# A graph attention stage: a second mask from adjacency xor mask takes the place of the adjacency operand in half of the source tiles

**Trace summary.** How to read it: one execution, slowest core, us unless ns; L and a number is a source line. 1 busy time by engine, 2 the same in 40 slices (tenths; PEclk the granted TensorE clock), 3 DMA queues, 4 the chain that set the end, 5 groups by cost and what they waited for, 6 DMA issues and landing times. The chain is left out here.

```text
span 2460.6 us, 40051 instructions
## 1 busy us (share of the span) xinstructions
PE 2060.6 (84%) x16165; PEld 1815.5 (74%) x16165; DVE 1309.9 (53%) x1672; ACT 1023.2 (42%) x1034; POOL 587.2 (24%) x380
## 2 busy tenths in 40 slices
PE   5686999999997844999975789747999999999990
PEld 4576999999997624999964678616888888888880
DVE  2658777787782943777759512243334334333324
ACT  4227867656640222555531113125345345335320
POOL 3354564465460113000016430050000000000005
PEclk7688999999998976999987899978999999999995
DMA  7609101100002026777746532137243333334307
GB/s 273 231 0 353 71 36 37 36 19 37 36 2 79 13 85 225 246 251 249 255 173 220 179 115 73 40 135 262 78 137 135 107 119 126 121 103 141 107 18 222
DMA packets 143803, 316.37 MB, mean 129 GB/s; under 512 B 10367, under 2 KB 34047, under 8 KB 139568
## 3 DMA queue, kind: packets, MB, share of 16 engines
q1 hardware_dynamic: 132800, 282.36, 32.6%
q0 software_dynamic: 10880, 32.20, 4.3%
HBM read 243.40 MB, written 74.58 MB: 129 GB/s over the span
## 5 line engine op out<-in xcount | busy, mean ns | idle before, releaser
L660 PE MATMUL attn_acc<-attn_m_parts,attn_mask 128*128 128x198 bf16 x4096 | 551.7, 253 | 47.0 <-DVE attn_mask L614 25.1
L664 PE MATMUL attn_acc<-attn_a_parts,gat_adj 128*128 128x99 bf16 x4096 | 551.2, 212 | 0.0
L660 PEld LDWEIGHTS attn_acc<-attn_m_parts,attn_mask 128*128 128x128 fp8e4 x4096 | 405.4, 99 | 50.6 <-issue 48.9
L574 ACT ACTIVATE attn_mask<-attn_s_row,gat_big_s 128x2048 fp8e4<-128x2048 f32 x192 | 364.9, 1988 | 159.2 <-PE attn_acc L660 141.7
L664 PEld LDWEIGHTS attn_acc<-attn_a_parts,gat_adj 128*128 128x128 fp8e4 x4096 | 408.8, 100 | 0.0
L1659 DVE TENSOR_TENSOR moe_w_lo<-moe_raw,moe_w_hi 128x2048 fp32r<-128x2048 f32 x64 | 146.7, 2293 | 233.6 <-ACT moe_w_hi L1616 233.6
L1616 ACT CAST moe_w_hi<-moe_raw 128x2048 fp32r<-128x2048 f32 x64 | 122.2, 1909 | 221.9 <-PE moe_y_ps L1587 192.8
L318 PE MATMUL moe_h_ps<-moe_x_hi,moe_w_hi 128*128 128x512 f32 x512 | 199.5, 390 | 1.6 <-DVE moe_x_lo L1664 1.6
L1587 PE MATMUL moe_y_ps<-moe_w_hi,moe_h_hi 128*128 128x512 f32 x512 | 200.1, 391 | 0.0
L1587 PE MATMUL moe_y_ps<-moe_w_hi,moe_h_lo 128*128 128x512 f32 x512 | 199.5, 390 | 0.0
L1587 PE MATMUL moe_y_ps<-moe_w_lo,moe_h_hi 128*128 128x512 f32 x512 | 199.4, 390 | 0.0
(11 more groups left out here) (283 smaller groups left out, 4431.2 us busy)
## 6 DMA issues: line engine op xcount, KB each, us to landing
moe_raw<-in_L_ffn_W_dram SPq DMA_DIRECT2D x64, 1024.0 KB, 5.3
moe_wg<-in_L_ffn_w_gate_dram SPq DMA_DIRECT2D x23, 768.0 KB, 6.0
moe_wu<-in_L_ffn_w_up_dram SPq DMA_DIRECT2D x23, 768.0 KB, 7.7
moe_wd<-in_L_ffn_w_down_dram SPq DMA_DIRECT2D x23, 768.0 KB, 9.1
adj_a<-in_adj_dram SPq DMA_DIRECT2D x16, 1024.0 KB, 4.9
attn_s_row<-s_rows SPq DMA_DIRECT2D x16, 1024.0 KB, 4.8
sym_a<-in_adj_dram SPq DMA_DIRECT2D x32, 512.0 KB, 4.2
sent<-all_zeros SPq DMA_DIRECT2D x1, 11776.0 KB, 38.3
```

The costliest lines, as they stand in the source:

```text
L574: act.activation(mask[u][:, j, :], s1_row[:, u, :], ACT.Sigmoid, bias=big_s2[:, j, h:h + 1], scale=BIG, saturate=False).then_inc(stepped, 1)
L660: mm = pe.matmul(o, mask[u][:, j, cols], m_parts[:, u, j].rearrange("p s c -> p (s c)"), start=(j == 0 and b % 2 == 0), stop=(j == NT - 1) ...
L664: mm = pe.matmul(o.rearrange("p (s c) -> p s c", s=3)[:, :, C1:2 * C1], adj8[:, j, cols], a_parts[:, u, j], start=False, stop=(j == NT - 1 ...
```

**Old kernel.**

| | us |
|---|---|
| median of three runs | 2463.58 (2462.46 to 2466.11) |
| the profiled execution | 2462.2 |
| its span, first to last instruction | 2460.6 |
| the attention's matmuls, first to last start | 203.1 to 779.7 |
| busy in the span: PE, DVE, ACT, POOL | 2060.6, 1309.9, 1023.2, 587.2 |

**Reference program.**

```
seq = (x @ W_seq).reshape(N, H, DH)                 # N = 2048, H = 16, DH = 32
score1, score2 = seq . a1, seq . a2                 # one number per node and head
scores = leaky_relu(score1[i] + score2[j], 0.2)     # i: target, j: source
scores = scores + (1 - adj) * -65500                # adj: 0 or 1
hidden[i] = softmax_j(scores) @ seq                 # per head
```

**Change tried.**

`adj8` is kept as minus one and zero (`isob` is negated and the adjacency subtracted from it). In 8-bit floats minus one has the sign bit and the bits of one, so mask and adjacency gives one as before, and adjacency xor that result gives minus one where there is an edge but no mask, and minus zero, which counts as nothing, where there are both. In quarters 1 and 3 (`SPLIT`) DVE makes this second mask, `below`, behind the and. There PE runs the mask with the 99 ea columns and `below` with the 99 eb columns. In quarters 0 and 2 the pair stays at 198 and 99 columns, with the minus now in the adjacency, so that no negated parts are needed: `prepare` loses the copy into `a_parts` and the negation, and ends with a subtraction in place and a cast. DVE compares three tiles per head instead of four (7, 11, 15), ACT makes thirteen instead of twelve. `combine` subtracts in place of adding. A tile is told free by the second matmul of a pair, the last tile of a head by the end of its half. The Sigmoid's bias gets 64 added, which settles ties.

```diff
+    COMPARED = (7, 11, 15)
+    SPLIT = (1, 3)
-                    pool.tensor_tensor(adj8[:, t, :], adjT[:, t, :], isob[:], ALU.add, saturate=False).then_inc(filled_p, 1)
+                    pool.tensor_tensor(adj8[:, t, :], isob[:], adjT[:, t, :], ALU.subtract, saturate=False).then_inc(filled_p, 1)
-                dve.tensor_scalar(big_s2[:], s2[:], BIG, None, ALU.mult).then_inc(ch_s, 1)
+                dve.tensor_scalar(big_s2[:], s2[:], BIG, TIE, ALU.mult, ALU.add).then_inc(ch_s, 1)
-            ch.link(ch.eng.tensor_tensor(mp[:, :, 2, :], rest[:], mp[:, :, 1, :], ALU.subtract))
-            ch.link(ch.eng.tensor_copy(a_parts[:, b], mp[:, :, :, C1:2 * C1]))
-            ch.link(ch.eng.tensor_scalar(mp[:, :, :, C1:2 * C1], a_parts[:, b], -1.0, None, ALU.mult))
+            ch.link(ch.eng.tensor_tensor(vals[:], vals[:], parts[:, b, :, :, 1, :], ALU.subtract))
+            ch.link(ch.eng.tensor_copy(parts[:, b, :, :, 2, :], vals[:]))
                     dve.tensor_tensor(four, four, at, ALU.bitwise_and).then_inc(masked, 1)
+                    if q in SPLIT:
+                        s = SPLIT.index(q)
+                        rest = below[u][:, 4 * s:4 * s + 4, :].rearrange("p t n -> p (t n)").bitcast(I32)
+                        dve.wait_ge(masked, NQ * h + q + 1)
+                        dve.tensor_tensor(rest, at, four, ALU.bitwise_xor).then_inc(flipped, 1)
+                                if q in SPLIT:
+                                    pe.wait_ge(flipped, len(SPLIT) * h + SPLIT.index(q) + 1)
-                                mm = pe.matmul(o, mask[u][:, j, cols], m_parts[:, u, j].rearrange("p s c -> p (s c)"),
-                                               start=(j == 0 and b % 2 == 0), stop=(j == NT - 1), skip_group_check=True)
-                                mm = pe.matmul(o.rearrange("p (s c) -> p s c", s=3)[:, :, C1:2 * C1],
-                                               adj8[:, j, cols], a_parts[:, u, j],
-                                               start=False, stop=(j == NT - 1), skip_group_check=True)
+                                if q in SPLIT:
+                                    first, second = 3 * C1, below[u][:, 4 * SPLIT.index(q) + j % 4, cols]
+                                else:
+                                    first, second = 6 * C1, adj8[:, j, cols]
+                                pe.matmul(o[:, 0:first], mask[u][:, j, cols], both[:, 0:first],
+                                          start=(j == 0 and b % 2 == 0), stop=(j == NT - 1), skip_group_check=True)
+                                mm = pe.matmul(o[:, 3 * C1:6 * C1], second, both[:, 3 * C1:6 * C1],
+                                               start=False, stop=(j == NT - 1), skip_group_check=True)
```

More of the change, by code:

```diff
@@ L36 @@
 BIG = 1e30
+TIE = 64.0
 FAR = 1.0e6
@@ L280, in step @@
                         f = NT - FILL + v // 4 + t // 4
-                        dve.tensor_tensor(adj8[:, f, :], adjT[:, f, :], isob[:], ALU.add, saturate=False).then_inc(filled_v, 1)
+                        dve.tensor_tensor(adj8[:, f, :], isob[:], adjT[:, f, :], ALU.subtract, saturate=False).then_inc(filled_v, 1)
                 norm(0, 0)
@@ L506, in attention, with compares, steps, until_used @@
     NQ = NT // 4
-    SIG = 3
-    W4 = N // 4
+    COMPARED = (7, 11, 15)
+    SPLIT = (1, 3)
+    NC_ = len(COMPARED)
+    NA = NT - NC_
+    def compares(last):
+        return sum(j <= last for j in COMPARED)
+    def steps(last):
+        return last + 1 - compares(last)
+    def until_used(eng, h, j):
+        if h >= 2 and j < NT - 1:
+            eng.wait_ge(mask_used, (h - 2) * (NT - 1) + j + 1)
+        elif h >= 2:
+            eng.wait_ge(half_done, START + 2 * (h - 1))
     with ExitStack() as st:
@@ L512, in attention @@
         mask = [c.sb(f"mask{u}", [P, NT, N], FP8) for u in range(2)]
[L513 to L516, removed]
+        below = [c.sb(f"below{u}", [P, 4 * len(SPLIT), N], FP8) for u in range(2)]
+        vals = c.sb("vals", [P, NT, 2, C1])
+        parts = c.sb("parts", [P, 2, NT, 2, 3, C1], BF16)
         sums = c.sb("sums", [P, HB, 2 * C1])
@@ L526, in attention @@
         passed_p, passed_t = c.sem("passed_pool"), c.sem("passed_pe")
[L528 removed]
+        LINKS = 9
         def prepare(ch, h, b):
[L532 removed]
             for w, e in ((0, ea), (1, eb)):
                 f = e[:, :, bass.ds(h, 1)]
[L535 removed]
+                ch.eng.tensor_tensor(vals[:, :, w, 0:DH], seq[:, :, bass.ds(h * DH, DH)],
                                      f.to_broadcast([P, NT, DH]), ALU.mult).then_inc(ch.sem, 1)
[L537 removed]
+                ch.eng.tensor_copy(vals[:, :, w, DH:C1], f).then_inc(ch.sem, 1)
             ch.n += 4
             ch.hold()
[L540 to L543, removed]
[L544 to L546 removed]
+            ch.link(ch.eng.tensor_copy(parts[:, b, :, :, 0, :], vals[:]))
+            ch.link(ch.eng.tensor_tensor(vals[:], vals[:], parts[:, b, :, :, 0, :], ALU.subtract))
+            ch.link(ch.eng.tensor_copy(parts[:, b, :, :, 1, :], vals[:]))
+            ch.link(ch.eng.tensor_tensor(vals[:], vals[:], parts[:, b, :, :, 1, :], ALU.subtract))
+            ch.link(ch.eng.tensor_copy(parts[:, b, :, :, 2, :], vals[:]))
         with nc.Block() as block:
@@ L558, in _ @@
                 for h in range(2, H):
[L559 to L560 removed]
+                    sp.wait_ge(stepped, (h - 1) * NA)
+                    sp.wait_ge(compared, (h - 1) * NC_)
                     sp.dma_start(s1_row[:, h % 2, :], s1_rows[h:h + 1, :].to_broadcast([P, N])).then_inc(rows_in[h % 2], 16)
@@ L604, in masks @@
                         dve.wait_ge(rows_in[u], 16 * (h // 2 + 1))
-                    for j in range(4 * q + SIG, 4 * q + 4):
-                        if h >= 2:
-                            dve.wait_ge(mask_used, (h - 2) * NT + j + 1)
+                    for j in COMPARED:
+                        if j // 4 != q:
+                            continue
+                        until_used(dve, h, j)
                         dve.tensor_scalar(mask[u][:, j, :], s1_row[:, u, :], ns2[:, j, h:h + 1], None,
                                           ALU.is_gt, saturate=False).then_inc(compared, 1)
-                    dve.wait_ge(compared, (h * NQ + q + 1) * (4 - SIG))
-                    dve.wait_ge(stepped, (h * NQ + q + 1) * SIG)
+                    if compares(4 * q + 3):
+                        dve.wait_ge(compared, h * NC_ + compares(4 * q + 3))
+                    dve.wait_ge(stepped, h * NA + steps(4 * q + 3))
                     four = mask[u][:, 4 * q:4 * q + 4, :].rearrange("p t n -> p (t n)").bitcast(I32)
@@ L618, in combine @@
                     dve.wait_ge(half_done, START + n + 1)
-                    dve.tensor_reduce(sums[:], acc[half][:, :, 0:6 * C1].rearrange("p b (s c) -> p b c s", s=3),
+                    dve.tensor_reduce(sums[:].rearrange("p b (w c) -> p b w c", w=2),
+                                      acc[half][:, :, 0:6 * C1].rearrange("p b (w s c) -> p b w c s", w=2, s=3),
                                       AX.X, ALU.add).then_inc(acc_free, 1)
@@ L623, in combine @@
                     ch.link(dve.tensor_tensor(num[:], sums[:, :, C1:2 * C1], gh.to_broadcast([P, HB, C1]), ALU.mult))
-                    ch.link(dve.tensor_tensor(num[:], num[:], sums[:, :, 0:C1], ALU.add))
+                    ch.link(dve.tensor_tensor(num[:], sums[:, :, 0:C1], num[:], ALU.subtract))
                     ch.link(dve.reciprocal(inv[:], num[:, :, DH:C1]))
@@ L658, in _ @@
                                 o = acc[half][:, b, 0:6 * C1]
-                                mm = pe.matmul(o, mask[u][:, j, cols], m_parts[:, u, j].rearrange("p s c -> p (s c)"),
-                                               start=(j == 0 and b % 2 == 0), stop=(j == NT - 1), skip_group_check=True)
-                                if half == 1 and b == HB - 1:
+                                if q in SPLIT:
[6 more added lines that the diff above has]
+                                               start=False, stop=(j == NT - 1), skip_group_check=True)
+                                if half == 1 and b == HB - 1 and j < NT - 1:
                                     mm.then_inc(mask_used, 1)
-                                mm = pe.matmul(o.rearrange("p (s c) -> p s c", s=3)[:, :, C1:2 * C1],
-                                               adj8[:, j, cols], a_parts[:, u, j],
-                                               start=False, stop=(j == NT - 1), skip_group_check=True)
                         mm.then_inc(half_done, 1)
```

14 lines of the change are left out of this document (8 added, 6 removed).

**Predicted.** PE (TensorE) was taken to set the attention's pace. Columns 85.4, less 5.7 (first head) and 2 (third head), gave 77.7 us off the profiled 2462.2: 2384.5, as a median 2386 us; range 2366 to 2432.

**Outcome.** Change in run time: -2.9%.

The changed kernel takes 2391.32 us in the median (2389.54 to 2393.24) against 2463.02 of the kernel before in the same comparison: 71.7 us less, a ratio of 0.971 (95% interval 0.9693 to 0.9727). The forecast was 2386, with 2366 to 2432 as its range. The direction and the size are those of the forecast; 5 us are missing, and the engine on which the forecast hung, VectorE, turned out to be full.

What follows compares the result with a forecast made beforehand.

Steps and rivals of the forecast that it cites:

- the engine on which the forecast hung, VectorE: Attention masks: VectorE needs 28.9 us per head (24.4 to 31.3) against PE's 30.7, so 1.8 us to spare.
- The columns: PE's split quarters: 2048 pairs each 41.7 ns shorter, 85.4 us gained (79 to 89).
- The rival of short matmuls: Split quarters: 99-column matmuls can't follow that fast; middle pace 2425 to 2459 us, chance 0.05; no gain or loss, 0.08.
- The first head: Attention's start: PE waits for masks, 3 us late, and 2.7 us of column gain is lost; -5.7 us (-3 to -9).
- The third head: Its score row lands late, so the last masks come after PE needs them: -2 us (0 to -5).
- The sum: Whole kernel: 85.4 - 5.7 - 2 = 77.7 us gained, giving a median of 2386 us.
- The sign I named for a correct step: In the changed profile, DVE waits for PE in most heads, by 1 to 2 us per head.
- The first rival: Attention: VectorE becomes the bound at some 33 us per head; about 2416 us, up to 2432; chance 0.14.
- Exclusion: Attention: VectorE and POOL block each other for whole instructions, 36.2 or 32.6 us per head; 2414 to 2463 us, chance 0.03.

Runs made afterwards that it cites:

- experiment 1: Changed kernel with all its masks, but TensorE multiplies split quarters with the old 198 and 99 columns, second mask unused: 2468.57 us, 1.0016 of the kernel before.
- experiment 5: Changed kernel without GpSimd's preparing of values from the third head on (wrong values, time alone), TensorE's loop kept: 2391.35 us, one run.
- experiment 11: Changed kernel, TensorE's loop kept, with two tiles per head compared on VectorE in place of three: 2392.79 us.
- experiment 2: Changed kernel with the xor of each split quarter run twice, a wait between: 2455.01 us, 63.7 more than the changed kernel.
- experiment 7: Changed kernel with four tiles per head compared on VectorE (3, 7, 11, 15), twelve on ScalarE: 2408.13 us, 16.8 more than the changed kernel.

**Why the prediction was right, and where a term was off.**

*The columns.* Forecast 85.4 us. In the steady heads an unsplit quarter of a half takes 4.15 us where it took 4.19, a split one 2.90; there are 64 of each, 64 x (0.04 + 1.29) = 85.1 us. This term held, and experiment 1 shows that nothing else gains by itself. The rival of short matmuls fell: 45.3 ns per matmul, sustained over a whole quarter, each with its load. The rule of the Trainium skill's page "TensorE: Matmul & The Clock Gate", section "Back-to-back issue gap" (some 81 ns at 128 columns), is not what this trace shows.

*The first head.* Forecast -5.7 us, measured -9.5: PE began 1.7 us later, as worked out, and its first head ended at 246.8 us, 4.1 later than in the kernel before, where the columns alone would have made it 5.3 shorter. Most of the 3.8 us that I missed is a step that the prediction left out. For quarter 3 it went from ACT's thirteenth tile (219.5) straight to the "and" and the xor, 224.5 to 225. But DVE compares tile 15 itself, behind the "and" of quarter 2 and beside POOL:

```profile
219.47 3.15 DVE L619 TENSOR_SCALAR attn_mask<-attn_s_row,gat_ns 128x2048 fp8e4<-128x2048 f32 x1
222.66 3.06 DVE L626 TENSOR_TENSOR attn_mask<-attn_mask,gat_adj 128x2048 int32<-128x2048 int32 x1
225.75 2.29 DVE L631 TENSOR_TENSOR attn_below<-gat_adj,attn_mask 128x2048 int32<-128x2048 int32 x1
228.19 0.20 PE L687 MATMUL attn_acc<-attn_parts,attn_mask 128*128 128x99 bf16 x1 [2.72 <-DVE attn_below L631]
```

So PE went on at 228.19, 3.2 to 3.7 us later than forecast. The clock adds 1.6 us: behind this wait PE fell to 1.2 GHz, and the quarter took 4.13 us in place of 2.90, the next one 4.48 in place of 4.15. Against both stands about 1 us that the prediction had rounded up (3 us late, where its own steps gave 2).

```profile
219.30:222.80 3.50, 3.10 (x26) 2.95 (x27) 3.47 (x3) 3.50 (x2) 3.33 (x2) 0.51 1.06 412
222.80:229.60 6.80, 4.08 (x73) 3.91 (x71) 6.76 (x3) 6.80 (x5) 0.78 (x1) 1.00 1.05 409
229.60:233.00 3.40, 3.40 (x43) 3.35 (x40) 2.24 (x3) 3.40 (x3) 0.00 (x0) 0.50 1.05 402
```

The earlier fall, from 219.3 us on, cost nothing, as PE had to wait for `below` until 228.19 in any case. A fall behind such a wait is not certain: in the kernels of experiments 5 and 11 PE waited 2.6 us before the same quarter, and it took 2.90 us.

*The third head.* Forecast -2 us for masks that come late. They came in time; instead the first turn cost 1 us more than before, since the low clock behind it lasted longer (6.8 us against 3.4). The six later turns, with the low clock behind them, cost 0.3 us more each than in the kernel before, 2 us in all. What makes a turn longer stays open.

*The sum.* 85.1 - 9.5 - 1 - 2 = 72.6 us; the attention's last matmul starts at 707.2 us, 72.5 before the old 779.7. The rest of the kernel, which the change doesn't touch, took 3.5 us longer in this one profiled execution, so its span fell by 69.0; the medians differ by 71.7. What those 3.5 us are stays open; over all the kernels of this record that rest takes 1681 to 1690 us.

*VectorE.* This is the step that was mis-sized. Its own work I put at 24.4 us per head; experiment 5 shows 24.0 busy, 24.6 with its gaps. For POOL's work beside it I took 4.5 us, and it is 6.2: DVE needs 30.8 us per head, near the bad end of my bounds (31.3), and not 28.9, so of the 1.8 us to spare nothing was there. I scaled the old cost by POOL's busy time. That cost was itself too low: 28.0 us is DVE's busy time without its gaps, 21.1 has the gaps in it, and on one basis POOL cost DVE 7.4 us and not 6.9. POOL's busy time I took as 11.8 us, and it is 15.6, because POOL is held up by DVE as well. And DVE, later than before, has its small operations beside POOL in one half of each head. The sign I named for a correct step, DVE waiting 1 to 2 us per head, did not show. That the time came out all the same is luck in this step: PE with its turns needs the same 61.6 us for two heads, and the lag costs nothing while the masks come 4 us early. The first rival had the bound right, and it had come all the way up: what more DVE needed was lost time at once, as experiments 2 and 7 show.

*Exclusion.* The rival to which I gave the smallest chance has the mechanism, and I misread. That DVE and POOL shut each other out for whole instructions, as the Trainium skill's page "SBUF — State Buffer", section "SBUF: two separate sides", has it, is what these traces show. In the kernel before, the "and" at 571.83 did not run beside POOL; two of POOL's instructions stand around it:

```profile
570.88 1.84 POOL L543 CAST attn_m_parts<-attn_rest 128x1056 bf16<-128x1056 f32 x1 [0.17 <-POOL attn_rest L542]
571.83 3.04 DVE L614 TENSOR_TENSOR attn_mask<-attn_mask,gat_adj 128x2048 int32<-128x2048 int32 x1
572.90 3.87 POOL L544 TENSOR_TENSOR attn_m_parts<-attn_rest,attn_m_parts 128x1056 bf16<-128x1056 f32 x1 [0.19 <-POOL attn_m_parts L543]
```

The "and" ends 2.15 us after the cast does, and alone it takes 2.29; POOL's subtraction ends 1.90 us after the "and", and its shortest in this trace takes 2.05. A record's length thus has in it the wait for the other engine. In the changed kernel it is the same: L641 and L642, 0.43 us each alone, end 0.29 us behind POOL's subtraction and 0.28 behind its cast.

```profile
441.40 2.12 POOL L554 TENSOR_TENSOR attn_vals<-attn_vals,attn_parts 128x1056 f32<-128x1056 f32 x1 [0.19 <-POOL attn_parts L553]
441.63 2.18 DVE L641 TENSOR_TENSOR attn_num<-attn_sums,gat_g 128x264 f32<-128x264 f32 x1
443.69 1.10 POOL L555 CAST attn_parts<-attn_vals 128x1056 bf16<-128x1056 f32 x1 [0.17 <-POOL attn_vals L554]
443.85 1.22 DVE L642 TENSOR_TENSOR attn_num<-attn_sums,attn_num 128x264 f32<-128x264 f32 x1
```

Between 285 and 640 us 70 of DVE's 218 instructions and 38 of POOL's 103 are more than 0.1 us longer than the shortest of their kind (same operation and shape). Every one of them ends by that shortest length, less 0.13 to 0.19 us, after the end of an instruction of the other engine. DVE's sum out of PSUM (1.79 to 1.81 us) and its reciprocal (0.20) are not held up. What was wrong in the rival is its price: POOL's 11.8 us hold its own waiting. The shortest of its nine instructions add up to 10.1 us, and by the rival's sum 24.4 + 10.1 - 3.6 = 30.9 us per head (an estimate from these records); 30.8 was measured.

**What to carry to other kernels.**

When a change gives work from the bounding engine to another, sum that other engine's work as it is beside its neighbours, not alone: here 24.6 us were 30.8, and the whole reserve was gone. Before sharing out such a cost in proportion, lay the two engines' records side by side: if each long record ends its short length behind the other engine's, they take turns, and the neighbour's own work has to be added. A gain that comes out as forecast may still end at two bounds at once; then each further step (a loop written out, 34 us in the kernel before) shows nothing until both are moved together. A wait of 2 to 3 us on TensorE can cost a second time, by the clock behind it, if no other wait follows that hides it.

**What was not expected of the hardware.**

Three small VectorE operations (264 or 256 elements, two inputs) take 0.43 us alone and 1.2 to 2.2 beside GpSimd's casts and subtractions, since they wait for the end of these (the rows under *Exclusion*); the "and" over 2048 elements goes from 2.29 to 3.1. In the other half of the head, where GpSimd is idle:

```profile
458.11 0.43 DVE L641 TENSOR_TENSOR attn_num<-attn_sums,gat_g 128x264 f32<-128x264 f32 x1
```

GpSimd's copies of 16 elements take 2.3 us beside VectorE's long operations, where they took 0.2 to 0.4 in the steady heads of the kernel before. Here too the copy ends 0.06 us behind the "and" that holds it up:

```profile
433.59 3.05 DVE L626 TENSOR_TENSOR attn_mask<-attn_mask,gat_adj 128x2048 int32<-128x2048 int32 x1
434.43 2.27 POOL L550 COPY attn_vals<-gat_ea 128x16 f32 x1
```

Pairs with 198 and 99 columns became 1% faster (4.15 for 4.19 us a quarter) when the 99 output columns lay in one run and not in three; that this is the cause was not tried.
